# Two attentions scheduled as one stream of head groups instead of batch by batch

**Profiler page.** How to read it: one execution, slowest core, us unless ns; L and a number is a source line. 1 busy time by engine, 2 the same in 40 slices (tenths; PEclk the granted TensorE clock), 3 DMA queues, 4 the chain that set the end, 5 groups by cost and what they waited for, 6 DMA issues and landing times. The chain is left out here.

```text
span 3726.0 us, 58851 instructions
## 1 busy us (share of the span) xinstructions
PE 3274.4 (88%) x17188; PEld 1887.7 (51%) x17189; DVE 2353.3 (63%) x5733; ACT 1625.5 (44%) x2337; POOL 1280.3 (34%) x1530
## 2 busy tenths in 40 slices
PE   4999998898978999999699799999999755599997
PEld 3666665675643444443466223333333244588886
DVE  2556654676867878876366588889888388122222
ACT  0332331553534555556244256666666512123332
POOL 0344554345772333333356400000000044234343
PEclk7999999899988999999899789999999977799999
DMA  2000000002455333331355732222222175544442
GB/s 88 16 20 21 21 14 6 15 11 85 158 154 111 107 112 100 105 112 55 105 206 207 167 77 85 89 76 87 83 89 76 58 252 213 193 148 144 148 145 73
DMA packets 261639, 375.44 MB, mean 101 GB/s; under 512 B 36258, under 2 KB 214546, under 8 KB 261522
## 3 DMA queue, kind: packets, MB, share of 16 engines
q1 hardware_dynamic: 249202, 337.23, 28.7%
q0 software_dynamic: 8480, 33.70, 2.3%
q10 hardware_dynamic: 3840, 3.15, 0.7%
HBM read 242.87 MB, written 130.80 MB: 100 GB/s over the span
## 5 line engine op out<-in xcount | busy, mean ns | idle before, releaser
L1680 DVE TENSOR_REDUCE full_mx<-full_psS 128x1 f32<-128x512 f32 x1024 | 648.5, 685 | 63.2 <-PE full_psS L1538 62.4
L1636 ACT ACTIVATE full_pT<-full_psT 128x1024 f32<-128x1024 f32 x512 | 496.1, 1021 | 217.6 <-PE full_psT L1560 214.6
L1240 ACT ACTIVATE causal_pT<-causal_psT 128x1024 f32<-128x1024 f32 (+3 forms) x512 | 334.1, 705 | 229.4 <-PE causal_psT L1168 228.7
L1538 PE MATMUL full_psS<-full_ks,full_qs 96*128 96x512 bf16 x1024 | 361.7, 397 | 19.8 <-DMA full_ks<-parts_dram 19.5
L1348 POOL TENSOR_SCALAR_AFFINE_SELECT causal_pT<-causal_pT 128x256 f32<-128x256 f32 x512 | 204.9, 406 | 406.7 <-ACT causal_pT L1240 402.6
L1291 DVE TENSOR_REDUCE causal_mx<-causal_psS 128x1 f32<-128x384 f32 (+1 forms) x512 | 305.7, 619 | 38.0 <-PE causal_psS L1150 34.5
L1146 PE MATMUL causal_psS<-causal_ks,causal_qs 96*128 96x128 bf16 (+3 forms) x1024 | 282.0, 314 | 38.5 <-DMA causal_ks<-parts_dram 19.5
L1560 PE MATMUL full_psT<-full_qs,full_ks 98*128 98x512 bf16 x1024 | 303.6, 381 | 7.7 <-issue 5.3
L1721 POOL TENSOR_TENSOR full_vp<-full_vd,full_one 128x1024 f32<-128x1024 f32 x16 | 30.3, 1892 | 720.2 <-DMA full_vd<-v_dram 720.2
L1577 PE MATMUL full_psO<-full_pT,full_vp 128*32 128x512 f32 x2048 | 272.7, 604 | 0.2
L1538 PEld LDWEIGHTS full_psS<-full_ks,full_qs 96*128 96x128 bf16 x1024 | 94.3, 97 | 335.6 <-DVE full_mx L1680 235.6
(11 more groups left out here) (260 smaller groups left out, 5820.2 us busy)
## 6 DMA issues: line engine op xcount, KB each, us to landing
exp_w<-in_moe_W SPq DMA_DIRECT2D x35, 1024.0 KB, 7.2
exp_rt<-rows_dram SPq DMA_DIRECT2D x35, 772.0 KB, 4.3
parts_dram<-rot_parts SPq DMA_DIRECT2D x16, 1536.0 KB, 6.0
causal_qs<-parts_dram SPq DMA_DIRECT2D x384, 64.0 KB, 2.2
parts_dram<-mid_parts SPq DMA_DIRECT2D x16, 1536.0 KB, 6.0
full_qs<-parts_dram SPq DMA_DIRECT2D x384, 64.0 KB, 2.2
causal_ks<-parts_dram SPq DMA_DIRECT2D x360, 64.0 KB, 2.2
full_ks<-parts_dram SPq DMA_DIRECT2D x360, 64.0 KB, 2.2
```

The lines of the kernel that those rows point to most:

```text
L1240: nc.scalar.activation(pT[:, u % 2, 2 * pr:2 * pr + 2, first_q(kt):T], psT[:, pr, :, first_q(kt):T], ACT.Exp, scale=HD ** -0.5).then_inc(e ...
L1538: last = nc.tensor.matmul(out, qs[p][0:KS, h, qt * P:(qt + 1) * P], ks[p][0:KS, h, 0:seen(qt)], start=True, stop=not causal)
L1636: nc.scalar.activation(pT[:, u % 2, 2 * pr:2 * pr + 2, first_q(kt):T], psT[:, pr, :, first_q(kt):T], ACT.Exp, scale=HD ** -0.5).then_inc(e ...
L1680: nc.vector.reduce_max(mx[:, qt, h:h + 1], psS[:, bank(b - 1, False, ("S", n)), 0:seen(qt)], axis=AX.X).then_inc(max_done, 1)
```

**Timings so far.**

| what | value |
|---|---|
| median time | 3732.36 us (3731.07 to 3737.74, 3 runs) |
| the profiled execution's own time | 3727.97 us |
| span of its profile | 3726.0 us |
| TensorE matmul busy | 3274.4 us (88%) |
| VectorE busy | 2353.3 us (63%) |
| ScalarE busy | 1625.5 us (44%) |
| GpSimd busy | 1280.3 us (34%) |
| mean granted TensorE clock | 0.94 of full speed |
| causal attention, first load to last store issued | 1101.3 to 1778.7 us |
| full attention, first load to last store issued | 2107.9 to 2951.6 us |

**Computes.**

```python
# causal attention (_L1_attn_ref)
attn = jnp.einsum('bqhd,bkhd->bhqk', q, k) / scale
mask = jnp.tril(jnp.ones((t, t), dtype=jnp.bool_))
attn = jnp.where(mask[None, None, :, :], attn, jnp.asarray(-1000000000.0, dtype=x.dtype))
attn = jax.nn.softmax(attn, axis=-1)
out = jnp.einsum('bhqk,bkhd->bqhd', attn, v).reshape(b, t, c)
# full attention (_L1_ffn_ref)
scores = jnp.einsum('bqhd,bkhd->bhqk', q, k) * scale
probs = jax.nn.softmax(scores, axis=-1)
attn = jnp.einsum('bhqk,bkhd->bqhd', probs, v).reshape(B, T, D_MODEL)
```

**Modification.** Both attentions come from one function. The unit of the schedule is a group of four heads, 64 of them in an attention. In the step of group G, TensorE makes the scores by keys and the values of G, the 16 row scores of group G + 2, the transpose of the 16 columns of maxima of G + 1 (one transpose of 128 x 16 instead of four), and the last unit's values and the outputs of group G - 1. The maxima's rows are made and sent per group, in two buffers (mx, mrow, m_loaded), and their bank M is waited for in each group. Row scores are dealt to a group's four units 6, 5, 3, 2 in the causal attention and 4, 4, 4, 4 in the full one. There is no end of a batch: the last unit's values and outputs of each group go into the next group's step. Ahead of group 0 come two steps with row scores alone. In the SyncE queue the loads of batch 1 (48 and v) now stand behind the sending of group 0's maxima and ahead of that of group 1's; in the loop, a group's loads stand behind the sending of the next group's maxima. The second attention's own function is dropped, and it takes the expansion of v from the causal one, in four pieces.

The core of the diff:

```diff
--- before.py
+++ after.py
...
-def causal_attention_phase(nc, k):
...
+def attention_phase(nc, k, tag, causal):
...
-        U = NH // G4 * J
         GR = NH // G4
+        U = GR * J
+        GROUPS = B * GR
+        TILES = G4 * J
+        AHEAD = 2
...
         pT = sb("pT", [P, 2, G4, T])
-        mx = sb("mx", [P, J, NH])
-        mrow = sb("mrow", [NH, 2, T], BF16)
+        mx = sb("mx", [P, 2, TILES])
...
-
-        SPREAD = U - 2
-
...
+        weights_ready = select_done if causal else exp_done
+
+        first_q = lambda kt: kt * P if causal else 0
+        seen = lambda qt: (qt + 1) * P if causal else T
+
+        PER_UNIT = (6, 5, 3, 2) if causal else (4, 4, 4, 4)
+        CUTS = {6: (0, 2, 4, 6), 5: (0, 1, 3, 5), 4: (0, 1, 3, 4), 3: (0, 1, 2, 3), 2: (0, 1, 2, 2)}
+        OUT_UNIT = 2
+        first_tile = lambda u: sum(PER_UNIT[:u])
+
+        def tiles_of(u, part):
+            cuts = CUTS[PER_UNIT[u]]
+            return range(first_tile(u) + cuts[part], first_tile(u) + cuts[part + 1])
+
+        ORDER = []
+        for _u in range(J):
+            for _part in range(3):
+                ORDER += [("S", n) for n in tiles_of(_u, _part)]
+                ORDER += [("M", 0)] if (_u, _part) == (0, 1) else []
+            ORDER += [("O", 0)] if _u == OUT_UNIT else []
+        SHIFT = {"S": AHEAD, "M": AHEAD - 1, "O": -1}
+        assert len(ORDER) % SLOTS == 0
+
+        def takes_part(b, g, kind):
+
+            shift = SHIFT[kind] if kind in SHIFT else 0
+            return not isinstance(b, int) or 0 <= GR * b + g + shift < GROUPS
+
+        def moved(b, i, p, g, by):
+
+            over, group = divmod(g + by, GR)
+            return b + over, i + (p + over) // 2, (p + over) % 2, group
+
+        bank = lambda what: ORDER.index(what) % SLOTS
...
-            def load_maxima(b, p):
-                sp.wait_ge(mrow_done, b + 1)
+            def load_maxima(b, p, g):
+                sp.wait_ge(mrow_done, GR * b + g + 1)
                 for n in range(2):
-                    sp.dma_start(qs[p][KS + n:KS + n + 1, :, :].rearrange("o h t -> o (h t)"), mrow[:, n, :]
-                                 ).then_inc(m_loaded[p], 16)
-
...
+            def step(b, i, p, g):
+                if takes_part(b, g, "M"):
...
+                    load_maxima(b1, p1, g1)
+                before, _, of, group = moved(b, i, p, g, -1)
+                if isinstance(before, int) and not 0 <= before < B - 2:
+                    pass
+                else:
+                    sp.wait_ge(pv_done, U * before + J * (group + 1))
+                    load_group(before + 2, of, group)
+                if g == 0 and not (isinstance(b, int) and b < 1):
+                    sp.wait_ge(att_done, GR * b)
+                    sp.dma_start(k.att_dram[b - 1], att[:]).then_inc(att_stored, 16)
+                if g == 1 and not (isinstance(b, int) and b >= B - 2):
                     sp.wait_ge(v_exp, J * (b + 1))
                     load_v(b + 2, p)
-                store(b)
...
+            load_stack(sp, 0, 0, 0, "q")
+            load_v(0, 0)
+            for g in range(1, GR):
                 load_stack(sp, 0, 0, g, "q")
-            load_v(0, 0)
+            step(-1, -1, 1, GR - 1)
             for g in range(GR):
                 load_group(1, 1, g)
             load_v(1, 1)
...
-            step(1, 1)
+            for b in range(2):
+                for g in range(GR):
+                    step(b, 0, b, g)
...
+            def scores_by_queries(b, i, p, g, n):
+                b1, i1, p1, g1 = moved(b, i, p, g, AHEAD)
+                h, qt = G4 * g1 + n // J, n % J
+                if n == 0:
+                    pe.wait_ge(stack_loaded[p1][g1], 16 * LOADS * (i1 + 1))
+                wait_for_bank(pe, b, g, ("S", n))
+                m = bank(("S", n))
...
+            def transpose_maxima(b, g):
+                G1 = GR * b + g + SHIFT["M"]
+                pe.wait_ge(max_done, TILES * G1 + TILES)
+                wait_for_bank(pe, b, g, ("M", 0))
+                nc.tensor.transpose(psS[0:TILES, bank(("M", 0)), 0:P], mx[:, (g + SHIFT["M"]) % 2, :], k.ident[:]
+                                    ).then_inc(mT_done, 1)
+
...
+            def step(b, i, p, g):
+                now = takes_part(b, g, "now")
+                for u in range(J):
+                    if now and u == 0:
+                        pe.wait_ge(m_loaded[g % 2], 32 * (2 * b + g // 2 + 1))
+                    for part in range(3):
+                        if part < 2 and now:
+                            scores_by_keys(b, p, g, u, part)
+                        if part == 2:
+                            if u > 0 and now:
+                                values(b, p, g, u - 1)
+                            elif u == 0 and takes_part(b, g, "O"):
+                                b1, _, p1, g1 = moved(b, i, p, g, -1)
+                                values(b1, p1, g1, J - 1)
+                        if takes_part(b, g, "S"):
+                            for n in tiles_of(u, part):
+                                scores_by_queries(b, i, p, g, n)
+                        if (u, part) == (0, 1) and takes_part(b, g, "M"):
+                            transpose_maxima(b, g)
+                    if u == OUT_UNIT and takes_part(b, g, "O"):
+                        transpose_outputs(b, g)
+
+            step(-1, -1, 1, GR - 2)
+            step(-1, -1, 1, GR - 1)
             pe.wait_ge(k_ones, 2)
-            step(0, 0, 0)
-            step(1, 0, 1)
+            for b in range(2):
+                for g in range(GR):
+                    step(b, 0, b, g)
             with pe.Fori(1, half_B - 1) as i:
                 for p in range(2):
-                    step(2 * i + p, i, p)
-            step(B - 2, half_B - 1, 0)
-            step(B - 1, half_B - 1, 1, last=True)
+                    for g in range(GR):
+                        step(2 * i + p, i, p, g)
+            for b in range(B - 2, B):
+                for g in range(GR):
...
+            values(B - 1, 1, GR - 1, J - 1)
+            transpose_outputs(B, 0)
...
+                                     ACT.Exp, scale=HD ** -0.5).then_inc(exp_done, 1)
 
             def read_outputs(b, g):
-                act.wait_ge(pv_done, U * b + J * (g + 1))
-                act.wait_ge(oT_done, GR * b + g)
+
+                act.wait_ge(pv_done, U * b + J * g)
+                if not (isinstance(b, int) and GR * b + g < 2):
+                    act.wait_ge(oT_done, GR * b + g - 1)
...
+            def negate_maxima(b, g):
+                G1 = GR * b + g + SHIFT["M"]
+                if not (isinstance(G1, int) and G1 < 2):
+                    act.wait_ge(m_loaded[(g + SHIFT["M"]) % 2], 32 * (2 * b + (g + SHIFT["M"]) // 2))
+                act.wait_ge(mT_done, G1 + 1)
+                nc.scalar.activation(mrow[(g + SHIFT["M"]) % 2][:, 0, :], psS[0:TILES, bank(("M", 0)), 0:P], ACT.Copy,
+                                     scale=-1.0).then_inc(mhi_done, 1)
+
+            def step(b, g):
+                for u in range(J):
+                    for pr in range(2):
+                        if takes_part(b, g, "now"):
+                            exponentials(b, g, u, pr)
+                    if u == 0:
+                        if takes_part(b, g, "M"):
+                            negate_maxima(b, g)
+                        if takes_part(b, g, "O"):
+                            read_outputs(b, g)
 
...
+            def maximum(G, n):
+                qt = n % J
+                if n == 0 and G >= 2:
+                    dve.wait_ge(mT_done, G - 1)
+                dve.wait_ge(s_done, TILES * G + n + 1)
...
+            def second_part(G):
+                dve.wait_ge(mhi_done, G + 1)
+                nc.vector.scalar_tensor_tensor(mrow[G % 2][:, 1, :], psS[0:TILES, bank(("M", 0)), 0:P], -1.0,
+                                               mrow[G % 2][:, 0, :], ALU.mult, ALU.subtract).then_inc(mrow_done, 1)
...
+            def step(G):
+                for kind, n in ORDER:
+                    of = G + SHIFT[kind]
+                    if kind == "S" and 0 <= of < GROUPS:
+                        maximum(of, n)
+                    if kind == "O" and 0 <= of:
+                        normalize(of)
+                    if (kind, n) == ("S", SECOND_AFTER) and 0 <= G + SHIFT["M"] < GROUPS:
+                        second_part(G + SHIFT["M"])
...
+            SECOND_AFTER = ORDER[ORDER.index(("M", 0)) + SLOTS - 1][1]
...
-def attention_phase(nc, k, tag, causal):
...
-
-            for p in range(2):
-                nc.gpsimd.memset(ks[p][KS:KX, :, :], 1.0).then_inc(k_ones, 1)
-                pool.wait_ge(k_ones, p + 1)
-            expand_v(0, 0, 0)
-            step(0, 0, 0)
-            step(1, 0, 1)
-            with pool.Fori(1, half_B - 1) as i:
-                for p in range(2):
-                    step(2 * i + p, i, p)
-            step(B - 2, half_B - 1, 0)
-            step(B - 1, half_B - 1, 1, last=True)
```

(171 more changed lines are left out.)

374 lines of the change are left out of this document (29 added, 345 removed).

**Effect.** Run time stayed within half a per cent, down by 0.47%.

| | before | after |
|---|---|---|
| median time | 3732.36 us (5 runs, 3731.07 to 3737.74) | 3716.34 us (5 runs, 3713.25 to 3719.31) |
| ratio | | 0.9953, 95% interval 0.9938 to 0.9967 |
| span of the profile | 3726.0 us | 3714.6 us |
| PE / DVE / ACT busy | 3274.4 / 2353.3 / 1625.5 us | 3248.5 / 2370.7 / 1640.4 us |

The kernel is 16 us faster, inside the forecast range but with 40% of the 40 us forecast. The two attentions moved in opposite directions. Each can be divided by the 64 times at which VectorE begins to write a group's normalized output, read from its timeline: the opening (first load issued to output 0), the steady part (output 0 to output 56, 14 batches), and the end (output 56 to output 63).

What follows compares the result with a forecast made beforehand. The prediction took TensorE's busy time to bound the steady batches. Its terms, 36 (steady parts) + 12 + 3 (openings) - 10 (ends), gave 41 us off 3732, likeliest 3692 us, range 3650 to 3728.

Steps and rivals of the forecast that it cites:

- The limit in the steady part: Steady batches of both attentions: TensorE's busy time is the floor, so at most 1.4 us (full) and 3.3 us (causal) return.
- The price of the bank's wait: Full attention's steady batches: with the maxima's bank waited for once a group, half the idle time is gained, 0.6 us a batch.
- the way to end slower: All 128 groups: the chain from maxima to next score stalls TensorE and VectorE 1 us each, some 3780 us; slower 0.12.
- The causal attention's steady gain: Causal attention's steady batches: removing the flush gains 1.8 us a batch of at most 3.3 us, counted 15 times.
- The opening: Each attention's start: 19 us off, less an 8 to 12 us stop behind loads; net gains 12 us (full), 3 us (causal).
- The end: Last batch of each attention: two of four groups now carry row scores, costing about 5 us each time, minus 10 together.

**Why the prediction was right in its direction and wrong in its size.**

**The main cause.** The change removes the flush at the end of each batch (the waits for the last maxima, values and outputs), but asks in every group of four heads for a bank that VectorE frees too late. Three PSUM banks are used in turn by the row scores (the matmuls from which VectorE takes each row's maximum), by the transposed maxima and by the transposed outputs. A row score has to wait until both halves of the transposed maxima, ScalarE's and VectorE's, have left their bank, and VectorE makes the second half behind a row maximum that it could take afterwards. In the full attention TensorE waits 0.54 us for it in each group, 2.2 us a batch, where the flush had cost 1.2 us of waits a batch. The steady batch, which is four groups, went from 50.00 to 51.08 us. With nothing changed but the place of that instruction, one score earlier, the full group fell from 12.77 to 12.12 us, the causal one from 9.62 to 9.06 us, and the whole kernel from 3716.3 to 3642.7 us, 74 us. What remained without that move is the causal attention's gain of 21 us less the full one's loss of 10 us, 11 us between the two profiled executions and 16 us between the medians. With only the causal attention made a stream and the full one left as before, the kernel took 3704.9 us. Of the 30 us missing between the forecast of 41 us and the 11 us of the two profiles, the full attention's steady part accounts for 24 us (9 forecast, -15.1 measured) and the causal one's for 6 us (27 forecast, 20.6 measured).

**The limit in the steady part: close in the full attention, not a limit in the causal one.** The prediction took TensorE's busy time of a batch as its floor, so that at most 1.4 us (full) and 3.3 us (causal) could come back. With the second half one score earlier the full batch takes 48.5 us against 50.0, 1.5 us less, with TensorE busy in all of it. The causal batch takes 36.25 us against 39.94, 3.7 us less, and less than the 36.78 us for which TensorE had been busy: its busy time fell with the schedule, to 35.1 us a batch in ten batches of that run, against 36.6 us before. Busy time read from a trace was no floor here; the profile models where a matmul ends, and why the busy time fell is not shown.

**The price of the bank's wait: wrong, and this is the step that failed.** The prediction had the bank of the transposed maxima waited for once a group, and priced that at half of the idle time that the flush leaves, so that 0.6 us a batch would be gained in the full attention. It costs 0.65 us a group, 2.6 us a batch, against 1.5 us given back: a loss of 1.08 us a batch, 15.1 us in the 14 batches between the first and the 57th of the 64 outputs, where 0.6 us a batch, 8 us, had been forecast as a gain. The order of VectorE's instructions, which the diff gives, had the answer: in the full attention, counted from 0, the second half stands behind the maximum of score 4 and the matmul that needs the bank is score 5, so that TensorE has no score ahead of VectorE at that point. The prediction named that chain as the way to end slower, at 1 us in each of 128 groups, but did not work its price out from the order; the length of one maximum, about 0.65 us (two take 1.29 us), would have been a close estimate.

**The causal attention's steady gain: near in size, wrong in its reason.** Forecast were 1.8 us a batch from the missing flush; 1.47 us came, so the size was luck. The change also deals the causal row scores 6, 5, 3, 2 to the four units of a group, of which the prediction says nothing. With the scores dealt 4, 4, 4, 4 the stream took 10.28 us a group, more than the 9.99 us of the old batches, and still 10.06 us with the second half earlier. That dealing is worth 0.66 us a group in the stream (1.00 us once the wait for the maxima's bank is gone), but a similar one is worth only 0.08 us a group in the old batches with their flush, where the kernel took 3727.8 us. So neither part does it alone. A part of the reason is shown: dealt evenly, TensorE waits 0.34 us in each group for the bank of the transposed outputs, and with 6, 5, 3, 2 it does not: the third item behind the outputs, the one that needs their bank, then falls into the next group's first unit. The rest stays open: most of the 0.66 us, 0.43 us, stands in the traces as longer busy time of TensorE for the same matmuls, and the old batches were dealt 6, 5, 3, 3 in three groups and 7, 6, 0, 0 in the last, so that run isn't a pure test of the dealing.

**The opening: right in its mechanism, the full attention's net gain partly by luck.** The prediction had the loads of batch 1 stand in the queue ahead of group 1's maxima and stop the stream for 8 to 12 us, which left gains of 12 and 3 us. The stop was 9.5 us in the full attention and 8.4 us in the causal one, which also waited 2.0 us for group 0's maxima, and the gains were 12.4 and 4.3 us. But the prediction's own terms for the full attention, 19 us for 32 row scores fewer less 8 to 12 us, give 7 to 11 us and not 12. With these loads issued one group at a time behind the maxima, the openings fell by 11.3 us (full) and 11.1 us (causal) more, and the kernel took 3704.0 us. The full opening without its stop was then 23.6 us shorter than before the change, so the 19 us were too small. In the trace, maxima ready at 2120.0 us were issued at 2133.65, behind 49 loads.

In the Trainium skill, the page "DMA: Bandwidth & Descriptors" (section "Anatomy of one DMA — SWDGE (gpsimd) path") says that any wait on a semaphore happens on the issuing sequencer before dispatch. The trace of the kernel before agrees: its SyncE queue was through with the loads at 2145.8 us and issued the maxima only at 2157.96, when VectorE had finished their rows at 2157.94 us.

**The end: right in its sum, partly by luck.** Forecast were 10 us lost, 5 us in each attention, as two groups of each last batch now carry row scores. The part behind the 57th output took 3.7 us (causal) and 7.4 us (full) more, 11.0 us. With the second half one score earlier it took only 1.4 and 4.8 us more than before the change, so 5 of the 11 us were again the wait for the maxima's bank, which leaves 6 us for the row scores and all else at the end.

**What to carry to other kernels.**

When a schedule asks more often for a resource that is handed on in turn, count for each time how far the reader is behind the writer at that point: with three banks, an instruction that frees a bank and stands behind the last item ahead of the one that needs it costs the whole handover each time, here 0.56 to 0.65 us in each group of the steady parts. In the full attention the removed flush was worth little more than its own waits (1.2 us a batch in the waits, 1.5 us measured), so that even a small wait in each of the four groups of a batch ate it. And a queue that issues its transfers one behind the other needs the small, urgent ones placed ahead of bulk loads that nothing waits for yet: here 24 us of issues held one group's maxima for 14 us.

**What the runs showed of the hardware.**

Two handovers between TensorE and VectorE cost more than the instructions between them: the 0.27 us instruction that frees the bank came with idle times of 0.54 us on TensorE and 0.48 us on VectorE behind it. Moving it by one score shortened the group by more (0.65 us) than the wait that the profile ascribed to it (0.54 us); the other 0.11 us had stood in the trace as busy time of TensorE, which fell from 48.93 to 48.50 us a batch for the same matmuls.

The 9.5 us stop also lowered TensorE's granted clock. Windows around it in the full attention's opening (start:end length, busy PE, PEld, DVE, ACT, POOL, granted TensorE clock, DMA share, GB/s):

```profile
2117.50:2127.50 10.00, 9.00 (x50) 2.56 (x49) 8.99 (x15) 6.38 (x8) 0.00 (x0) 1.00 0.47 137
2127.50:2137.00 9.50, 0.18 (x1) 0.00 (x0) 0.69 (x1) 0.00 (x0) 0.12 (x1) 0.67 0.53 155
2137.00:2140.50 3.50, 3.32 (x10) 1.03 (x10) 1.23 (x2) 2.00 (x2) 2.20 (x4) 0.50 0.00 0
2140.50:2150.00 9.50, 8.96 (x52) 2.98 (x52) 7.58 (x15) 5.38 (x8) 0.00 (x0) 0.97 0.17 48
```

After the stop TensorE was granted 0.50, its lower level of 1.2 GHz, while it was busy for 3.32 of 3.5 us, and then 0.97. Two matmuls of the scores by keys took 1.03 us there and 0.60 us at the full clock. In the Trainium skill, the page "TensorE: Matmul & The Clock Gate" (section "What's actually happening") says that the throttled state is the default and that activity releases it; this trace agrees.
